# Two score steps between the preparation's products, and rounding of small weights on GpSimd

## The edit

- Step 0 now stands at the U product of pair 2 (VectorE: 3), step 1 at pair 4, and step 2 at pair 7; the common loop begins at step 3. From step 3 on (FILL) each engine keeps the order of the later steps; before it was from step 5.
- GpSimd rounds the bias, head 0's marker and the V and O weights of pairs 4 to 7, which ScalarE did.
- The bias is put into pair 0's two U banks ahead of the product, by two products per bank of 512 columns, where it was two per half bank of 256, behind each product.
- From V of pair 1 on the preparation uses five banks in turn.
- The shared expert's weights are loaded at step 6 and rounded at steps 9 to 13 (before: in the preparation and at steps 1 to 5), since the rounded Wv and Wo lie in their place.

```diff
-        FILL = 5
+        FILL = 3
...
-        plan_bank = [c % 8 if c < NPRE - 6 else 3 + (c - NPRE + 7) % 5 for c in range(NPRE)]
+        C_BANKS = number["V", 1, 0]
+        plan_bank = [c % 8 if c < C_BANKS else 3 + (c - C_BANKS) % 5 for c in range(NPRE)]
+        plan_bank[NPRE - 4:] = [3, 4, 5, 3]
...
+        pe_steps = {("U", 2, 0): 0, ("U", 4, 0): 1, ("U", 7, 0): 2}
+        act_steps = {("U", 2, 0): 0, ("U", 4, 1): 1, ("U", 7, 1): 2}
+        dve_steps = {("U", 3, 0): 0, ("U", 4, 0): 1, ("U", 7, 0): 2}
...
 # GpSimd
             for c, (kind, j, n) in enumerate(w_plan):
-                if (kind, j) == ("V", 2):
+                if (kind, j) == ("V", 0):
                     for s in (-1, 0):
                         tile_step(s, s % 2)
-                if (kind, j) == ("V", 1):
-                    pool.wait_ge(bo_hi, 1)
+                if (kind, j) == ("O", 6):
+                    tile_step(1, 1)
+                low, raw, high = (w_piece(kind, j, n, name) for name in ("low", "raw", "high"))
+                if kind in "VO" and j >= 4:
+                    pool.wait_ge(wv_in, 32)
+                    pool.wait_ge(wo_in, 32)
+                    pool.tensor_copy(high, raw).then_inc(pool_hi, 1)
+                    pool.wait_ge(pool_hi, ("V", "O").index(kind) + j - 1)
+                else:
+                    pool.wait_ge(pre_w_hi, c + 1)
+                pool.tensor_tensor(low, raw, f32(high), ALU.subtract).then_inc(pre_w_lo, 1)
+                if (kind, j) == ("O", 0):
...
+                    pool.tensor_tensor(head0[0:1, :], head0_raw[0:1, :], zeros[0:1, 0:P], ALU.add).then_inc(pool_hi, 1)
+                    pool.tensor_tensor(boh[0:1, :], bo_row[0:1, :], zeros[0:1, 0:D], ALU.add).then_inc(pool_hi, 1)
+                    pool.wait_ge(pool_hi, 2)
                     pool.tensor_tensor(bol[0:1, :], bo_row[0:1, :], f32(boh[0:1, :]), ALU.subtract).then_inc(bo_lo, 1)
-                pool.wait_ge(pre_w_hi, c + 1)
...
-            tile_step(1, 1)
+            tile_step(2, 0)
+            tile_step(3, 1)
...
 # ScalarE
-                    if j <= 5:
+                    if j <= 1:
                         high(j + 9)
-                    if j == 5:
+                    if j == 2:
                         normed(0)
                         normed(1)
-                    if j == 0:
-                        act.wait_ge(wo_in, 32)
-                        act.wait_ge(head0_ok, 1)
-                        act.activation(head0[0:1, :], head0_raw[0:1, :], ACT.Copy)
-                        act.activation(boh[0:1, :], bo_row[0:1, :], ACT.Copy).then_inc(bo_hi, 1)
...
 # TensorE
-                if c == NPRE - 2:
-                    wait(pe, pre_dve, last_use(c, (0,)))
-                    tile_step(0, 0)
+                if (kind, j, i) in pe_steps:
+                    s = pe_steps[kind, j, i]
+                    wait(pe, pre_dve, last_use(c, {0: (0,), 1: (0, 1, 2), 2: (6, 7)}[s]))
+                    tile_step(s, s % 2)
...
+                    if (j, i) == (0, 0):
+                        pe.wait_ge(bo_lo, 1)
+                        wait(pe, pre_dve, last_use(c, (plan_bank[c + 1],)))
+                        for n in range(2):
+                            for a, part in enumerate((boh, bol)):
+                                pe.matmul(ps[:, plan_bank[c + n], :].rearrange("p (b d) -> p b d", b=2), head0[0:1, :],
+                                          part[0:1, :].unsqueeze(1).to_broadcast([1, 2, D]), start=a == 0, stop=False,
+                                          skip_group_check=True)
...
-                        if j == 0:
-                            pe.wait_ge(bo_lo, 1)
-                            pe.matmul(bank[:, b * D:(b + 1) * D], head0[0:1, :], boh[0:1, :], start=False, stop=False)
-                            last = pe.matmul(bank[:, b * D:(b + 1) * D], head0[0:1, :], bol[0:1, :], start=False, stop=True)
...
-            pe.wait_ge(pre_dve, last_use(NPRE, (1, 2)))
-            tile_step(1, 1)
-            pe.wait_ge(pre_act, NPRE)
-            pe.wait_ge(pre_dve, NPRE)
-            pe.wait_ge(small_in, 80)
-            steps(NT, 0, 6, tile_step, begun=2)
+            steps(NT, 0, 6, tile_step, begun=3)
```

More of the change, by code:

```diff
@@ L109, in xattn_moe @@
         yrow = sb("yrow", [P, YRING, D], F32)
+        pre = ExitStack()
+        woh = sb("woh", [P, NJ, D], F32R, pre)
+        pre.close()
         ws13h = sb("ws13h", [P, KD, 2 * H], F32R)
         ws2h = sb("ws2h", [P, KH, D], F32R)
+        pre = ExitStack()
+        wvh = sb("wvh", [P, 2, INNER], F32R, pre)
+        pre.close()
         raw = ExitStack()
@@ L156, in xattn_moe @@
         pre = ExitStack()
+        ctxTh = sb("ctxTh", [P, 2, BK], F32R, pre)
+        ctxTl = sb("ctxTl", [P, 2, BK], F32R, pre)
+        sb("prob_of_prep", [P, 2, HK], F32, pre)
         raw = ExitStack()
@@ L162, in xattn_moe @@
         wol = sb("wol", [P, NJ, D], F32R, pre)
[L163 to L166, removed]
         pre.close()
@@ L262, in xattn_moe @@
         small_in = sem("small_in")
-        bo_hi = sem("bo_hi")
+        pool_hi = sem("pool_hi")
         bo_lo = sem("bo_lo")
@@ L471, in tile_step @@
                 if has(t, NT):
+                    if s == 2:
+                        sp.wait_ge(pre_pe, number["V", NJ - 1, 0] + 1)
                     wait(sp, x2_ok, t - 1)
@@ L494, in _ @@
             sp.dma_start(bs13[:, H:2 * H], sb3.rearrange("(a d) -> a d", a=1).to_broadcast([P, H])).then_inc(small_in, 16)
[L495 to L501, removed]
-            tile_step(0, 0)
+            for s in (-1, 0, 1, 2):
+                tile_step(s, s % 2)
             sp.wait_ge(pre_pe, NPRE)
@@ L516, in load_w2, with load_shared @@
                 sp.dma_start(w2_raw[HR:HR + 1, e, KH - 1, :], b2[e, :].rearrange("(a d) -> a d", a=1)).then_inc(raw2_in[e // 2], 16)
+            def load_shared():
+                sp.dma_start(ws13[:, :, 0:H], sw1.rearrange("(k p) h -> p k h", p=P)).then_inc(sw_in, 16)
+                sp.dma_start(ws13[:, :, H:2 * H], sw3.rearrange("(k p) h -> p k h", p=P)).then_inc(sw_in, 16)
+                sp.wait_ge(raw2_zero, 1)
+                sp.dma_start(ws2[:, 0:KH - 1, :], sw2[0:(KH - 1) * P, :].rearrange("(c p) d -> p c d", p=P)).then_inc(sw_in, 16)
+                sp.dma_start(ws2[0:HR, KH - 1, :], sw2[(KH - 1) * P:H, :]).then_inc(sw_in, 16)
+                sp.dma_start(ws2[HR:HR + 1, KH - 1, :], sb2.rearrange("(a d) -> a d", a=1)).then_inc(sw_in, 16)
             def begin_step(s, par):
                 tile_step(s, par)
+                if s == 6:
+                    load_shared()
                 if s in (13, 14, 15, 16, 17):
@@ L536, in shared_x @@
                 sp.dma_start(xrow[:, m, :], xn2T_dram[i, :, :]).then_inc(xrow_in[m], 16)
-            steps(NT, 3, 6, begin_step, begun=1)
+            steps(NT, 3, 6, begin_step, begun=3)
             for half in xn2_out + x2_out + xn2T_out:
@@ L600, in _ @@
             pool.memset(head0_raw[0:1, 0:NK], 1.0).then_inc(head0_ok, 1)
-            pool.memset(ws2[:, KH - 1, :], 0.0).then_inc(raw2_zero, 1)
             def tile_step(s, par):
@@ L635, in _ @@
             for c, (kind, j, n) in enumerate(w_plan):
-                if (kind, j) == ("V", 2):
+                if (kind, j) == ("V", 0):
                     for s in (-1, 0):
                         tile_step(s, s % 2)
-                if (kind, j) == ("V", 1):
-                    pool.wait_ge(bo_hi, 1)
+                if (kind, j) == ("O", 6):
[10 more added lines that the diff above has]
+                if (kind, j) == ("O", 0):
+                    pool.wait_ge(head0_ok, 1)
+                    pool.wait_ge(zeros_ok, 1)
+                    pool.wait_ge(wo_in, 32)
+                    pool.tensor_tensor(head0[0:1, :], head0_raw[0:1, :], zeros[0:1, 0:P], ALU.add).then_inc(pool_hi, 1)
+                    pool.tensor_tensor(boh[0:1, :], bo_row[0:1, :], zeros[0:1, 0:D], ALU.add).then_inc(pool_hi, 1)
+                    pool.wait_ge(pool_hi, 2)
                     pool.tensor_tensor(bol[0:1, :], bo_row[0:1, :], f32(boh[0:1, :]), ALU.subtract).then_inc(bo_lo, 1)
-                pool.wait_ge(pre_w_hi, c + 1)
-                low, raw, high = (w_piece(kind, j, n, name) for name in ("low", "raw", "high"))
-                pool.tensor_tensor(low, raw, f32(high), ALU.subtract).then_inc(pre_w_lo, 1)
-            tile_step(1, 1)
+            tile_step(2, 0)
+            tile_step(3, 1)
             pool.wait_ge(small_in, 80)
@@ L651, in _ @@
             pool.memset(yrow[:, :, :], 0.0).then_inc(zero_ok, 1)
+            pool.memset(ws2[:, KH - 1, :], 0.0).then_inc(raw2_zero, 1)
             pool.memset(ones[:, :], 1.0).then_inc(const_ok, 1)
@@ L691, in begin_step @@
                     pool.memset(w2_raw[:, EARLY2:E, KH - 1, :], 0.0).then_inc(pad2_zero, 1)
-                if s == 3:
+                if s == 11:
                     pool.wait_ge(sw_hi, 1)
```

(66 more changed lines are left out.)

## What the kernel has to compute

```python
def xattn(x, context, Wq, Wk, Wv, Wo, bo):            # 16 heads of 64, 4 x 1024 rows of 256
    q = (x @ Wq).reshape(B, Nq, h, dh)
    k = (context @ Wk).reshape(B, Nk, h, dh)          # 4 x 64 context rows of 192
    v = (context @ Wv).reshape(B, Nk, h, dh)
    scores = einsum('bqhd,bkhd->bhqk', q, k) * scale
    attn = softmax(scores)
    return einsum('bhqk,bkhd->bqhd', attn, v).reshape(B, Nq, h * dh) @ Wo + bo

x = x + xattn(layernorm(x), ctx_768, Wq, Wk, Wv, Wo, bo)
x = x + ffn(layernorm(x), ...)                        # 8 experts, top 2, and a shared expert
```

## Where the time went without the edit

| | before |
|---|---|
| median of 3 runs | 720.87 us (719.5 to 721.56) |
| profiled execution | 721.85 us, span 720.0 us |
| TensorE busy in the span | 667.5 us (93%) |
| VectorE busy | 530.1 us (74%) |
| GpSimd busy | 425.2 us (59%) |
| ScalarE busy | 393.9 us (55%) |
| chain that ended last | TensorE 71%, VectorE 10% |

### Profiler output for the unedited kernel

How to read it: one execution, slowest core, us unless ns; L and a number is a source line. 1 busy time by engine, 2 the same in 40 slices (tenths; PEclk the granted TensorE clock), 3 DMA queues, 4 the chain that set the end, 5 groups by cost and what they waited for, 6 DMA issues and landing times.

```text
span 720.0 us, 16792 instructions
## 1 busy us (share of the span) xinstructions
PE 667.5 (93%) x4662; PEld 625.4 (87%) x4663; DVE 530.1 (74%) x1072; ACT 393.9 (55%) x1251; POOL 425.2 (59%) x489
## 2 busy tenths in 40 slices
PE   8896789999999999976899999999999999999976
PEld 7795579998898789875798999999999999999966
DVE  5665688888987888768999766666666666666795
ACT  5685578777677668656643344444444444444422
POOL 5424565454568678665364357777777777775390
PEclk9888999999999999996999999999999999999998
DMA  8302223345537887547631335544444444455793
GB/s 245 82 15 61 72 82 103 103 126 166 168 82 131 177 150 123 139 109 128 130 75 38 82 55 76 75 74 73 73 73 73 73 73 73 73 102 95 191 412 137
DMA packets 77044, 79.03 MB, mean 110 GB/s; under 512 B 21738, under 2 KB 70228, under 8 KB 76980
## 3 DMA queue, kind: packets, MB, share of 16 engines
q1 hardware_dynamic: 56932, 53.66, 29.5%
q0 software_dynamic: 15760, 18.96, 16.3%
q10 hardware_dynamic: 4288, 5.64, 2.3%
HBM read 47.22 MB, written 31.01 MB: 109 GB/s over the span
## 4 chain that ended last, share of the span: by engine, by line
PE 71%; DVE 10%; issue 7%; POOL 5%; DMA 3%; ACT 3%; SPq 0%; DVEq 0%; ACTq 0%; POOLq 0%
PE ps L1275 58%; PE ps L1482 4%; PE ps L1337 3%; DMA xin<-in_x 2%; PE ps L1474 2%; DVE uv L1201 1%; PE ps L1321 1%; POOL prob L630 1%; DVE hTl L1188 1%; DVE w13l L1159 1%; POOL slots_scratch L677 1%; PE ps L1306 1%; POOL rs L621 1%; ACT prob L805 1%; PE ps L1376 1%
## 5 line engine op out<-in xcount | busy, mean ns | idle before, releaser
L734 POOL DMA_INDIRECT acc_scratch<-yrow,slots x71 | 112.8, 1588 | 72.3 <-ACT yrow L930 56.0
L930 ACT ACTIVATE yrow<-ps,slots 128x256 f32<-128x256 f32 x71 | 33.7, 474 | 147.8 <-PE ps L1275 147.8
L1275 PE MATMUL ps<-AU,pTh 128*128 128x256 f32 x512 | 99.9, 287 | 0.0
L1201 DVE TENSOR_TENSOR uv<-ps,b 128x704 f32<-128x704 f32 x71 | 63.3, 891 | 47.2 <-PE ps L1275 47.2
L1275 PE MATMUL ps<-w13h,uxTh 128*128 x284 | 97.8, 344 | 0.0
L1275 PE MATMUL ps<-AU,xTh 128*128 128x512 f32 x256 | 96.4, 421 | 0.3 <-DVE xTl L1070 0.3
L677 POOL DMA_INDIRECT slots_scratch<-record,slot x64 | 67.9, 1061 | 40.8 <-DMA slots_scratch<-record,slot 27.3
L1275 PE MATMUL ps<-w13h,uxTl 128*128 x284 | 91.6, 322 | 0.0
L1275 PE MATMUL ps<-w13l,uxTh 128*128 x284 | 91.3, 321 | 0.0
L727 POOL DMA_INDIRECT xrow<-xn_scratch,slots x71 | 70.2, 989 | 26.3 <-issue 19.2
L1275 PEld LDWEIGHTS ps<-AU,pTh 128*128 128x128 f32 x512 | 81.2, 188 | 0.0
(11 more groups left out here) (237 smaller groups left out, 1979.5 us busy)
## 6 DMA issues: line engine op xcount, KB each, us to landing
sums<-acc_scratch SPq DMA_DIRECT2D x16, 512.0 KB, 10.6
w_raw<-in_L_ffn_w SPq DMA_DIRECT2D x16, 352.0 KB, 4.6
xin<-in_x SPq DMA_DIRECT2D x32, 128.0 KB, 3.0
xres<-in_x SPq DMA_DIRECT2D x32, 128.0 KB, 3.0
acc_scratch<-x SPq DMA_DIRECT2D x32, 128.0 KB, 2.2
xn_scratch<-xn SPq DMA_DIRECT2D x32, 128.0 KB, 2.8
xn2T_scratch<-xn2T SPq DMA_DIRECT2D x32, 128.0 KB, 3.6
xrow<-xn2T_scratch SPq DMA_DIRECT2D x32, 128.0 KB, 4.1
```

Source lines behind the costliest of these rows:

```text
L734: pool.indirect_dma_start(acc_dram[u % 2], bass.IndirectOffsetOnAxis(ap=slots[:, u, 0:1], axis=0), yrow[:, m % YRING, :], None, compute_op ...
L930: act.activation(yrow[:, y, :], ps[:, 6 + m % 2, 0:D], ACT.Copy, scale=slots[:, bass.ds(u, 1), 1].bitcast(F32)).then_inc(y_ok, 1)
L1201: dve.tensor_tensor(uv[:, :, :], ps[:, 1 + 2 * p:3 + 2 * p, 0:H], bias, ALU.add).then_inc(bias_ok, 1)
L1275: last = pe.matmul(out, stationary(k, a), moving(k, b), start=(k == 0 and i == 0), stop=(k == n - 1 and i == len(PARTS) - 1 and not more))
```

## Measured

Change in run time: -1.3%.

The changed kernel takes 708.98 us (median of 4 runs, 707.91 to 711.08), the kernel before 720.18 us beside it (719.34 to 721.56): a ratio of 0.9869, 95% interval 0.9844 to 0.9894, or 11.2 us less. The profiled execution took 707.94 us with a span of 706.2 us. All ratios are of fast runs alone, and one of the ten runs with the order alone (722.95 us) was slow and is left out of its figures.

The account below looks back on a forecast made before the run. From the value and output products on, TensorE was taken to be held by others or run slow. Terms -10.2, -2.2, -2 and +3 made about -11 us: 710 us predicted, between 704 and 716.

Parts of the forecast that it names:

- the score steps' move into the preparation: Two score steps, 10.2 us standing alone, move into the 28.6 us after the second value product, with about 11 us free: -10.2 us.
- the terms for the bias: Before the second value product: -2.2 us for TensorE's wait, and -2 us for fused bias products and some clock.
- 3 us of waits: In the stage with the moved score steps, ordered waits between ScalarE, VectorE and GpSimd: +3 us.
- Nearly free: The shared weights' rounding goes into later steps, whose TensorE is full, and should cost nearly nothing; no figure given.
- The other side: Merged stage: TensorE waits for row 2's mean from GpSimd, clock stays half, over 14 us longer, about 724 us; slower 0.04.

## Afterwards

### Why the total was right and its largest step wrong

The forecast was 710 us, the kernel takes 708.98 us. That the sum came out is luck: its largest term, the score steps' move into the preparation, is worth nothing that the runs can tell, the terms for the bias were about half of what the bias part brings, and the order inside the first steps was left out.

**The main cause: the bias part, mis-sized.** The forecast gave 2.2 us for the wait before the second value product and 2 us for fused bias products and some clock. With that part alone (GpSimd rounds the bias, and four products of 512 columns put it in ahead of U) the kernel before went from 721.74 to 714.07 us, a ratio of 0.9891 (0.9835 to 0.9947): 7.7 us of the 11.2. In the kernel before TensorE idles 2.19 us before the second value product and then runs at a granted clock of 0.50 from 30 to 40 us, the level of 1.2 GHz. With the bias part alone the clock is 1.00, 2.4 GHz, from 20 to 50 us. The second value product then starts 1.6 us earlier, and the stage from it to step 1's transposition, behind which the first scores follow, falls from 28.6 to 22.5 us. These 6.1 us are the clock and the fewer, wider bias products together. The Trainium skill, in "TensorE: Matmul & The Clock Gate" (Part 1: the HAM clock gate), has the slow level as the default that activity releases; the trace before agrees in that the clock falls behind the idle time and comes back under products without a gap (0.87 from 40 to 50 us). Both halves of the part are needed. With GpSimd's rounding alone, and the bias products of 256 columns left between the products of U, the clock still fell (0.66 from 30 to 40 us, behind a wait of 0.97 us), the 3.3 us won by tile 0's logits were lost again among the tiles, and the kernel took 721.78 us against 722.15. With the products of 512 columns but ScalarE's rounding, in the changed kernel, the wait of 2.18 us and a clock of 0.66 came back and it took 716.36 us against 708.98. Whether the bias products help by filling the gap or by being fewer and wider, no run separates.

**The step that failed: "The score steps move into the 28.6 us ... about 11 us are free".** The forecast counted 10.2 us for two score steps that would no longer stand alone, less 3 us of waits. With steps 0 to 2 put back to the end of the preparation, and the rest of the change kept, the kernel takes 709.34 us against 708.98: the move is worth 0.4 us, which is within the spread. The 11 us were the stage's length less VectorE's 17.2 us of work, and the bias part alone, which the same change brings, takes 6.1 of them out of the stage (28.6 to 22.5 us). At full clock the stage without the steps is 20.95 us long (second value product to step 1's transposition), so by the same count about 3.75 us were free, not 11. To the end of the last U product it takes 19.3 us without the steps (25.64 to 44.9) and 30.3 with them (26.94 to 57.3): the two steps lengthen it by 11 us instead of 3. The timelines of ScalarE and VectorE after show how: the eight exponentials of 64 columns and the one of 512 of tile 0 stand ahead of a U eviction in ScalarE's list, VectorE waits for that eviction, and TensorE then waits 2.90 us for the low half of V. Behind this wait its clock falls (products of 256 columns go from 0.28 to 0.41 us, and the granted clock is 0.83 from 50 to 60 us).

```profile
44.51 0.31 ACT L833 ACTIVATE prob<-ps,nmax 128x64 f32<-128x64 f32 x1
...
46.83 0.67 ACT L837 ACTIVATE prob<-prob 128x512 f32<-128x512 f32 x1
47.34 0.64 ACT L847 ACTIVATE AU<-ps 128x512 fp32r<-128x512 f32 x1
```

```profile
48.02 0.69 DVE L1160 TENSOR_TENSOR AU<-ps,AU 128x512 fp32r<-128x512 f32 x1 [2.35 <-ACT AU L847]
```

What is left, 2.3 us by tile 2's scores, is 1.2 us by tile 3's scores and gone by tile 0's logits (56.92 us from the second value product, against 57.11 with the steps behind). Ahead of tile 3's scores VectorE's scaling of the maxima takes 1.89 us beside GpSimd's normalisation and clearing of buffers, and TensorE waits 3.35 us; with the steps behind the scaling takes 0.77 us and the wait is 1.35 us. The two rows, with the steps inside and behind:

```profile
64.60 1.89 DVE L1081 TENSOR_SCALAR nmax<-hmax 128x8 f32<-128x8 f32 x1
```

```profile
65.31 0.77 DVE L1080 TENSOR_SCALAR nmax<-hmax 128x8 f32<-128x8 f32 x1
```

Behind its longer wait TensorE runs tile 3's scores in part at half clock: from their start to the next transposition they take 4.4 us (66.59 to 71.03) with the steps inside and 2.9 us (66.46 to 69.32) with them behind. These 1.6 us are more than the 1.2 that were left. The two transpositions, inside and behind:

```profile
71.03 0.38 PE L1330 MATMUL ps<-ident,xn 128*128 128x128 f32 x2
```

```profile
69.32 0.38 PE L1329 MATMUL ps<-ident,xn 128*128 128x128 f32 x2
```

**What was left out: the order inside the first steps.** The forecast did not price it. With that order alone (maxima ahead of the low half, transposition behind the scores, ScalarE a norm at a time) the kernel before took 716.56 us against 721.74, a ratio of 0.9926 (0.9889 to 0.9964), 5.2 us less.

**"Nearly free": the shared weights' late rounding.** Alone it gave 724.15 us against 722.15, with an interval that holds no change (0.9995 to 1.0043). It is free in the net only: 3.1 us are won before tile 0's logits and 2.7 us paid back by tile 8's.

The single parts add up to -7.7 - 5.2 + 2.0 - 0.4 = -11.3 us, against 11.2 us measured. That they agree so closely proves little: the intervals of the ratios leave 3.8 to 11.9 us for the bias part and 2.6 to 8.0 us for the order, and the order and the late rounding both shorten the same scaling of the maxima. The rounding of Wv and Wo on GpSimd and the five banks were not tried alone.

**The other side.** The forecast's way to a slower kernel was a wait of TensorE for row 2's mean from a GpSimd that is late, with the half clock throughout, 724 us. It did not come: the clock is 1.00 from 20 to 50 us, and GpSimd has tile 2's mean at 40.0 us, ahead of the ScalarE norm that uses it at 43.75 us.

### What to carry to other kernels

Slack that is read from a stretch at half clock is not slack for work moved there: subtract first what the change itself takes out of the stretch, and only then ask what fits (here 3.75 us by that count, not 11). Where TensorE has a gap of a microsecond before a product, a small product that depends on nothing new can stand in it, and may be worth more by the clock it keeps than by its own time: here the bias as four products ahead of U, beside its rounding on GpSimd, took the kernel from 721.78 to 714.07 us. And an instruction list that is read in order makes moved work block whatever stands behind it, even on an engine with time to spare: here nine exponentials ahead of one eviction on ScalarE, which was busy 6.70 of the 10 us from 40 to 50 us.

### What the runs showed of the hardware

A VectorE instruction that takes 0.17 us alone, the scaling of eight maxima per partition in SBUF, took 1.68 and 1.69 us beside a GpSimd subtraction of 1.70 us, and 0.17 us again in the same steps once that subtraction was elsewhere. The Trainium skill, in "GPSIMD Engine Reference" (Specifications), says that GpSimd's SBUF interfaces are shared with VectorE, with contention for VectorE instructions in a two-port mode or with two SBUF inputs; the trace agrees that the two contend, and in it VectorE's instruction ends as GpSimd's does (77.98 and 77.95 us). The scaling reads one tensor, so of the two conditions only the mode is left, and no run shows it.

With GpSimd's rounding alone, the granted clock fell within 2 us behind a wait of only 0.97 us with products of one row behind it: matmuls of 256 columns behind such a product went from 0.38 to 0.58 us, the others from 0.28 to 0.41 us. The wait alone does not decide it: in the kernel before, a wait of 1.65 us at 57.16 us, with the full products of the scores behind it, was followed by no fall (1.00 from 50 to 60 us).
